# Graph layer and routed experts on one core: VectorE makes the gate's bias before it mixes, in each turn of the fused stage

### Which function is being tuned?

```python
def _L0_gnn_ref(x, w1, w2, w3, b1, b2, b3, edge_row, edge_col, edge_val):
    n = x.shape[0]
    support = x @ w1
    trans = x @ w2 + b2
    gate = jax.nn.sigmoid(x @ w3 + b3)
    msgs = support[edge_col] * edge_val[:, None]
    agg = jax.ops.segment_sum(msgs, edge_row, num_segments=n)
    out = jax.nn.relu(agg + b1)
    return trans + gate * (out - trans)

def _L0_ffn_ref(x, Wg, W, V, W2):
    gate_logits = jnp.einsum('bsd,de->bse', x, Wg)
    topv, topi = jax.lax.top_k(gate_logits, K)          # K = 2 of E = 8
    w = jax.nn.softmax(topv, axis=-1)
    gw = jnp.sum(w[..., None] * jax.nn.one_hot(topi, E, dtype=x.dtype), axis=-2)
    y = jnp.zeros_like(x)
    for e in range(n_experts):
        h = jax.nn.silu(jnp.einsum('bsd,df->bsf', x, W[e])) * jnp.einsum('bsd,df->bsf', x, V[e])
        y = y + gw[..., e:e + 1] * jnp.einsum('bsf,fd->bsd', h, W2[e])
    return y

x = x + _L0_gnn_ref(_layernorm(x, axis=-1), w1, w2, w3, b1, b2, b3, src, dst, edge_weight)
x = x + _L0_ffn_ref(_layernorm(x, axis=-1)[None], Wg, W, V, W2)[0]
```

### What was edited?

In each turn of the fused stage VectorE has its three first pieces of work in another order. Before, it was the mixes, the low part of the next tile, the gate's bias. After, it is the gate's bias, the mixes, the low part of the next tile. Nothing else differs, and no operation is added or taken away.

```diff
             for i in range(LAST_TURN):
                 t = LEADS + i
+                if t < TILES:
+                    gate_bias(t)
                 for b in mixed_in(i):
                     mix(b)
                 if t < TILES:
                     xT_low(t + 1)
-                    gate_bias(t)
                 for g in closed_in(i - 4):
                     slots_of(g)
                 for b in mixed_in(i - 2):
```

### What did one profiled run look like?

The page is one execution under the profiler, slowest core; times in us unless marked ns, Lnnn a source line. Parts: engine busy times, 40 slices in busy tenths (PEclk is TensorE's granted clock), DMA queues, the critical chain, the costliest instruction groups (busy, mean ns, idle before and its releaser), DMA issues. The chain is left out here.

```text
span 1236.6 us, 23609 instructions
## 1 busy us (share of the span) xinstructions
PE 1118.9 (90%) x6486; PEld 963.2 (78%) x6486; DVE 908.2 (73%) x2165; ACT 618.3 (50%) x1539; POOL 902.1 (73%) x1007
## 2 busy tenths in 40 slices
PE   4898989999999799989799999972999999999997
PEld 2687877777878588777687877761999999999996
DVE  6557588887886488878988888862677777777775
ACT  2333333333333265567465656550566666666664
POOL 1767377767775558878888889885588888788885
PEclk9899989999999898989999999965899999999999
DMA  8999866676675766867566766721477778787620
GB/s 298 333 376 364 288 154 155 168 167 146 162 173 116 256 220 214 225 202 217 191 216 190 239 194 194 227 69 38 96 137 137 132 138 142 137 142 137 100 32 1
DMA packets 115323, 220.27 MB, mean 178 GB/s; under 512 B 21322, under 2 KB 26442, under 8 KB 115200
## 3 DMA queue, kind: packets, MB, share of 16 engines
q1 hardware_dynamic: 79520, 155.95, 38.6%
q0 software_dynamic: 35680, 62.81, 28.8%
HBM read 129.79 MB, written 103.05 MB: 188 GB/s over the span
## 5 line engine op out<-in xcount | busy, mean ns | idle before, releaser
L1376 PE MATMUL bank<-w_hi,xT_hi 128*128 128x512 f32 x624 | 262.4, 421 | 34.0 <-DVE gate_in L1029 17.3
L1376 PE MATMUL bank<-w_hi,xT_lo 128*128 128x512 f32 x624 | 252.6, 405 | 0.0
L1376 PE MATMUL bank<-w_lo,xT_hi 128*128 128x512 f32 x624 | 251.2, 403 | 0.0
L1534 PE MATMUL bank<-wV_parts,pageT_hi 128*128 x848 | 212.8, 341 | 1.8 <-DVE pageT_lo L958 1.8
L748 POOL DMA_INDIRECT out_rows<-page_out,row_of x106 | 169.9, 1603 | 53.4 <-issue 35.6
L1536 PE MATMUL bank<-wV_parts,pageT_lo 128*128 x848 | 189.7, 224 | 0.0
L1376 PEld LDWEIGHTS bank<-w_hi,xT_hi 128*128 128x128 f32 x624 | 122.7, 197 | 63.1 <-DVE gate_in L1029 19.4
L1536 PEld LDWEIGHTS bank<-wV_parts,pageT_lo 128*128 128x128 f32 x848 | 164.3, 194 | 0.0
L1534 PEld LDWEIGHTS bank<-wV_parts,pageT_hi 128*128 128x128 f32 x848 | 161.6, 191 | 2.3 <-issue 2.2
L736 POOL DMA_INDIRECT page_x<-out_rows,row_of x106 | 120.6, 1137 | 40.7 <-issue 30.6
L1376 PEld LDWEIGHTS bank<-w_hi,xT_lo 128*128 128x128 f32 x624 | 121.9, 195 | 27.9
(11 more groups left out here) (189 smaller groups left out, 2788.8 us busy)
## 6 DMA issues: line engine op xcount, KB each, us to landing
agg<-b_all SPq DMA_DIRECT2D x20, 1024.0 KB, 5.6
xT_in<-in_xT SPq DMA_DIRECT2D x79, 256.0 KB, 3.9
x_in<-in_x SPq DMA_DIRECT2D x79, 256.0 KB, 3.1
agg_in<-agg SPq DMA_DIRECT2D x79, 256.0 KB, 4.5
out_rows<-x SPq DMA_DIRECT2D x79, 256.0 KB, 4.7
lead_rows<-base_gate SPq DMA_DIRECT2D x35, 512.0 KB, 3.9
lead_in<-lead_rows SPq DMA_DIRECT2D x35, 512.0 KB, 5.7
slots<-page_meta SPq DMA_DIRECT2D x1, 4480.0 KB, 24.3
```

What stands on the lines that cost most here:

```text
L1376: last = nc.tensor.matmul(ps, a[:, c, :], b[:, c, :], start=n == 0, stop=n == len(terms) - 1)
L1534: nc.tensor.matmul(out_hi_lo, hi[:, c, :], weights[:, bass.ds(pair[e] * 2 * P, 2 * P)], start=c == 0, stop=False)
```

### What were the times without the change?

| | before |
|---|---|
| time, median of 3 runs | 1235.16 us (1233.57 to 1235.39) |
| profiled execution, its own time | 1238.37 us |
| its span in the profile | 1236.6 us |
| mean granted TensorE clock | 0.947 of full speed |
| TensorE matmul busy | 1118.9 us, 90% |
| VectorE busy | 908.2 us, 73% |
| GpSimd busy | 902.1 us, 73% |
| ScalarE busy | 618.3 us, 50% |

### Faster or slower?

Change in run time: +0.27%.

| | before | changed |
|---|---|---|
| time, median | 1234.07 us (21 runs) | 1237.97 us (21 runs) |
| ratio to before, 95% interval | | 1.0027 (1.0015 to 1.0040) |
| ratio, measured a second time | | 1.0039 (1.0024 to 1.0054) |
| profiled execution, its own time | 1238.37 us | 1236.88 us |
| its span | 1236.6 us | 1235.1 us |

The change made the kernel slower by about 0.3%, some 3 to 5 us. The forecast was 10 us faster. The changed kernel was profiled twice; the first execution (1261.04 us) was disturbed in the last stage, which the change does not touch, so the rows here are of the second. That execution is one of the changed kernel's fastest: its span is shorter than the one of before, mainly because its first stages ended some 3 us earlier, and what the change did is read from the fused stage alone.

The account below looks back on a forecast made before the run. It took TensorE, close to full in the fused stage, as the limit: 26.6 us of bias waits, bound 31.8 us. It counted 14 waits x 0.74 us, 10.4 us, so 1235 - 10 = 1225 us, range 1212 to 1237 us.

Parts of the forecast that it names:

- The mixes move back by 0.74 us plus a short wait for the product; the mixed tile has slack of most of a turn.: VectorE's mixes in the fused stage: 0.74 us plus a short wait later, with the mixed tile's slack most of a turn.
- the next gate's product waits for the low part alone, 0.74 us earlier.: TensorE in the fused stage: with the bias first, the next gate's product waits only for the low part, 0.74 us earlier.
- The forecast gain of 10.4 us: TensorE's waits for the gate's and transform's biases in the fused stage: 14 waits shortened by 0.74 us each, 10.4 us.
- The loop through ScalarE: Fused stage: bias waits for low part, that for ScalarE, its sigmoid for the bias, 78.8 us; bias first opens it.
- The slower case that was named: Later mixes delay GpSimd's tiles; TensorE's third wait grows 0.2 us a turn beyond the gain, about 1244 us; chance 0.14.

### Why was the prediction wrong?

The prediction said 1225 us, 10 us faster. The kernel took 1237.97 us against 1234.07 us, 0.27% slower (0.15% to 0.40%), and a second comparison gave 0.39%.

**The main cause.** In each of the 44 turns of the fused stage in which VectorE adds biases, the change puts a piece that needs TensorE's gate product of the same turn at the front of VectorE's work, so the mixes, which need nothing of that product, wait for it as well. With that wait alone added to the kernel before, and no work moved, it took 1.0091 of its time. With the mixes first, then the bias, then the low part, the kernel took 0.9954; the same kernel with the one wait ahead of the mixes took 1.0037, the same as the change within the noise. The wait costs 0.8% to 0.9% of the time, about 10 to 11 us, by both pairs. In the changed kernel VectorE waits 44.7 us for the product, in 25 turns; with the mixes first, then the bias, then the low part, it waits 9.2 us in 6. That this wait is the cause is shown by adding it alone; by what way it reaches TensorE is shown only in part, as said below.

**What the change gives, and what it takes.** The change is two moves. The bias ahead of the low part, with the mixes left in front, gave 0.46% (0.27% to 0.64%). In that order VectorE's wait for the high part shrank from 38.9 to 19.8 us, since 0.75 us of bias work now fills it; that this is where the gain comes from is read from the trace and was not isolated. The mixes behind the bias then took 0.85% of the time (1.0039 less 0.9954). The sum is the small loss that was measured.

**The step that failed first: "The mixes move back by 0.74 us plus a short wait for the product; the mixed tile has slack of most of a turn."** The sum of the prediction had no term for that wait. Over the stage it was 44.7 us, 1.8 us each of the 25 times, up to 3.8 us, and holding the mixes for it cost 0.8% to 0.9% of the time, as much as the whole gain of 10 us that was forecast. The wait was called short from one turn of the kernel before:

```profile
526.63 0.74 DVE L1200 SCALAR_TENSOR_TENSOR x<-agg_in,lead_in 128x512 f32<-128x512 f32 x1
...
526.78 0.39 PE L1376 MATMUL bank<-w_hi,xT_lo 128*128 128x512 f32 x1
...
530.68 1.95 PE L1456 MATMUL bank<-wg_c,x1T 128*128 128x8 f32 x16
...
532.50 0.50 PE L1376 MATMUL bank<-w_hi,xT_hi 128*128 128x512 f32 x1
```

VectorE (DVE in the rows) began to mix at 526.63 there, while the last matmul of the product ended at about 527.17, so even in that turn the bias, put first, would have waited some 0.5 us (an estimate from these two rows). The slack of the mixed tile did hold toward TensorE, whose wait for GpSimd's tiles went from 8.6 to 7.0 us. What had none in the turn of the changed kernel that was looked at was VectorE: it was idle for 1.48 us, then busy for 9.3 us without a gap, and TensorE waited 0.64 us for the low part and 0.66 us for the transform's bias.

**The step "the next gate's product waits for the low part alone, 0.74 us earlier."** That product needs both the bias and the low part, and in either order the mixes, the low part and the bias all come before it. Where VectorE is busy throughout, the last of three pieces ends at the same time in any order. TensorE's 13.5 us of waits for the bias turned into 16.7 us of waits for the low part. The forecast gain of 10.4 us was 14 waits for the biases, of the gate and the transform, times 0.74 us; the two sorts of wait together went from 26.6 to 32.1 us instead. The turn above shows why a late bias need not cost anything: it was made at 531.71, some 4.5 us after its product, and ended at 532.45, and TensorE, busy with other products, began the next gate's product at 532.50 with no wait recorded.

**The loop through ScalarE** (the bias waits for the low part, the low part for ScalarE, and ScalarE's sigmoid for the bias). It was real as a chain of waits and did not set the time. Its 78.8 us of wait for the bias shrank to 5.6 us with the change, and ScalarE's wait for GpSimd's tiles went from 53.6 to 128.5 us. With VectorE untouched and the sigmoid moved behind the squares of the mixed tiles, that wait went as well and the kernel took 1.0012 (0.9998 to 1.0025) of the time before, with VectorE's wait for the high part at 40.0 us against 38.9 us.

**The slower case that was named** was TensorE waiting longer for GpSimd's tiles. The kernel did come out slower, but by another way: that wait was 8.6 us before and 7.0 us with the change. Where the mixes were put last of the three, the kernel took 1.025, and even there that wait was 8.6 us, as before, while TensorE's wait for the end of VectorE's turn went from 13.1 to 37.2 us.

**What stays open.** In the profiled executions TensorE's idle time in the stage is 31.0 us before, 37.7 us changed and 35.2 us in the faster order (mixes, bias, low part); the rest of the differences is in how long the same matmuls were busy (368.6, 363.7 and 359.6 us, in the same order), at granted clocks of 0.95, 0.97 and 0.97. So the faster order gains in busy time, not in idle time, in its one trace. The wait added to it tells the same from the other side: its stage grew by 8.5 us with TensorE idle for 35.2 us as without it, and all of the growth is busy time, 368.2 us at a clock of 0.95. Added to the kernel before, the wait cost 6.4 us of idle and 4.6 us of busy time. Over whole executions the clock was 0.953 to 0.960 in the faster order and 0.944 to 0.953 with the wait in it, so this is not a matter of one trace alone. The wait causes the loss; how much of it, and of the gain, passes through the clock was not separated. The Trainium skill ("Perfetto Trace Analysis", section "Matmul Optimizations") states that TensorE scales its power with utilization and wants matmuls back to back. The traces fit that only in part: the slowest order, with the most idle time (50.6 us), had the lowest clock, 0.93, but the kernel before, with the least, had 0.95, below the change.

### What carries over to other kernels?

On an engine that takes its work in order, moving a piece forward moves its waits forward too, and everything behind it inherits them: ask of the first piece of a turn what it waits for, and put work that is ready ahead of it. If a consumer needs several pieces of one engine, their order among themselves does not help it unless one of them is waiting for something else; so look at what fills that wait. Here the order that pays is ready work first, then the piece that fills the wait for another engine, then the piece that has to wait.

A large wait in the table (78.8 us here) is no measure of what can be gained from it. Ask what the engine would wait for next, and try it by moving that engine's own work, which took one reordering here.

### What did the runs show of the hardware that was not expected?

VectorE's busy time is not a constant of its work. The same operations in the stage took 334.9 us before and 316.6 us in the changed kernel. The largest part of the difference is the low part, which averaged 1.24 us before and 1.00 us in the changed kernel (51.9 us and 42.1 us over 42 of them). In both timelines 28 of the 42 overlap an addition on GpSimd; 21 of them took over 1 us before and 12 in the changed kernel, and none of the other 14 did. The last mixing operation had a median of 0.69 us and a longest of 1.60 us in both. Those 18.3 us were no gain: the stage got 1.8 us longer.
